# Layer 0 feed-forward: halves swapped by DMA, first pass ahead of the context relay, one output product a tile

## Chip, cores and metric

The kernel runs on one core of one Trainium2 chip. The metric is the device time of one execution in microseconds (us), the median of several runs.

## The reference, cut to what matters

Two adaptive-layernorm layers over 2048 tokens of 128 channels. The change sits in layer 0's feed-forward, in the residual behind it, and in the start of layer 1's attention.

```python
# layer 0: x = x + ga * causal_attention(h); then
h = _layernorm(x) * (1 + cb) + sb
gf = _global_net(h.mean(tokens))              # three small layers, sigmoid: one scalar
out = h
for _ in range(3):                            # NUM_CYCLES
    tf = _coupling_net(out)                   # 128 -> 128 -> 64 -> 32 -> 1, gelu between, sigmoid
    coupling = 0.1 + adaptive_range * (0.7 * gf + 0.3 * tf - 0.5) * 2.0
    out = out + coupling * _twist(out)        # o_r,o_i,p_r,p_i -> p_r,-p_i,-o_r,o_i
x = x + gb * out
# layer 1: h = _layernorm(x) * (1 + ca) + sa; full attention over 2048 keys, scores through
# sps_pro (score times a band factor) before the softmax; then a routed expert layer
```

## The kernel before

Features lie on the partitions and tokens run along the free axis, in four chunks of 512 (`chunk_of(r, u)`: half r = 1 holds chunks 0 and 1, half r = 0 holds chunks 2 and 3). Every engine has its own instruction list, written by hand; engines meet through semaphores, and an engine that waits holds up everything behind the wait in its list.

**Feed-forward.** The state of pass `cyc` is `ybuf[:, cyc]`. `twisted` on PE (TensorE) multiplies chunk k by a signed permutation, `fetch_twisted` on ACT (ScalarE) copies the result to `vT`. Each pass runs `layer1` to `layer4` on PE with `gelu1` to `gelu3` and a tanh on ACT between them, half 1 running about half a pass ahead of half 0. DVE (VectorE) then makes `coupling` = th * cpl_b + cpl_a (for half 0 ACT does this, line 630), multiplies it by `vT` (line 997) and adds the state (line 1000). Since the twist of the new state is the old twist minus coupling times the old state, `lose` keeps `vT` up to date on DVE. `context_layer` 0 to 2 is the relay for `gf`: a PE product of one column, an ACT function, three times over, after the mean of all four chunks is known. PE has `pe.wait_ge(wvp_ready, 1)` after the relay and only then starts layer 3 of pass 0; ACT has `act.wait_ge(scalars_ready, 1)` at the same point. `stay_warm` issues products that nobody reads.

**Output.** `output_state(g)` adds, per 128-token tile, the residual (through the identity) and the last state (through `gb0_diag`, the gate on a diagonal); `output_gain(g)` adds the last gain through `gb0_diag`. So a tile takes three products that turn features back to tokens. DVE takes layernorm statistics from PSUM (`residual_stats`), POOL (GpSimd) the reciprocal root (`ln_rstd`, line 427), ACT copies the residual to `xres` (`save_residual`, line 651), DVE normalizes from that copy (`residual_norm`, line 811), and POOL adds `add1_row` to `xres` (line 479).

**Start of layer 1's attention.** `first_norm` (PE) turns a chunk, `first_norm_affine` (ACT, line 527) fetches it, `kv_job` (PE) and `fetch_kv` (ACT, lines 674 and 677) make k, v and q chunks in the order of `KV_JOBS`. `early_scores` (line 1483) makes the first query tile's 2048 scores in two halves; ACT fetches each (line 660); DVE's `bands(0)` puts the band factor on them and takes their maximum (line 1116); POOL scales it (line 484); ACT exponentiates (line 703); PE turns the probabilities (`turn`, line 1520) and weighs values (line 1529). From the second query tile on the work repeats every 8.8 us.

Of the kernel before, what the change touches and what calls it, by code (L numbers as in the profile page):

```python
# [5 lines left out]
P = 128  # L6
C = 512
TPC = C // P

ALU = mybir.AluOpType  # L10
# [24 lines left out]
def build(nc, x, Wq, bq, Wk, bk, Wv, bv, cn_w1, cn_b1, cn_w2, cn_b2, cn_w3, cn_b3, cn_w4, cn_b4,  # L35
# [6 lines left out]
    assert D == P and H2 == 64 and H3 == 32 and T == 16  # L42
    SCALE0 = float(D) ** -0.5
    SCALE1 = float(HEAD_DIM_L1) ** -0.5

    with ExitStack() as ctx:
# [10 lines left out]
        yT_last = ybuf[:, 2, :]  # L57
# [7 lines left out]
        twist = sb("twist", [P, P])  # L65
# [25 lines left out]
        gb0_diag = sb("gb0_diag", [P, P])  # L91
# [28 lines left out]
        cpl_b = sb("cpl_b", [P, 1])  # L120
        wqkv1 = sb("wqkv1", [P, 3, P])
# [19 lines left out]
        rstd = sb("rstd", [P, 4 * T])  # L141
        nrm = sb("nrm", [P, G, TPC, P])
# [15 lines left out]
        max1 = sb("max1", [P, 2])  # L158
        minus_unit = sb("minus_unit", [P, 1])
# [10 lines left out]
        cpl = band[:, 0:2, :].rearrange("p b t -> p (b t)").bitcast(F32).rearrange("p (r u t) -> p r u t", r=2, u=2)  # L170
        gain = band[:, 2:4, :].rearrange("p b t -> p (b t)").bitcast(F32).rearrange("p (r u t) -> p r u t", r=2, u=2)
        loss = sign[:, 0, :, :].rearrange("p b t -> p (b t)").bitcast(F32).rearrange("p (r u t) -> p r u t", r=2, u=2)
# [91 lines left out]
        tw_psum = sem("tw_psum")  # L264
        tw_ready = sem("tw_ready")
# [3 lines left out]
        cpl_ready = sem("cpl_ready")  # L269
        cpl_lost = sem("cpl_lost")  # L270
        scalars_ready = sem("scalars_ready")
        res_saved = sem("res_saved")
        gain_ready = sem("gain_ready")
# [33 lines left out]
        def width(i, c):  # L307
# [5 lines left out]
        KV_JOBS = (("k", 0, 2), ("v", 0, 3), ("q", 0, 0), ("k", 1, 1), ("v", 1, 2), ("k", 2, 3), ("k", 3, 4),  # L313
                   ("v", 2, 5), ("v", 3, 4), ("q", 1, 7), ("q", 2, 6), ("q", 3, 7))
        HALF = 2 * C
        HALVES = S // HALF
        TWIST_BANK = (6, 5, 7, 1)
        CONTEXT_BANK = 7
        FFN_OUT_BANK = (0, 1, 4, 5)
# [38 lines left out]
        def _(sp):  # L358
# [42 lines left out]
        def _(pool):  # L401
# [30 lines left out]
            pool.memset(twist[:, :], 0.0)  # L432
# [5 lines left out]
            for j0, src, sgn in ((0, 64, 1.0), (32, 96, -1.0), (64, 0, -1.0), (96, 32, 1.0)):  # L438
                pool.affine_select(out=twist[:, j0:j0 + 32], in_=twist[:, j0:j0 + 32],
                                   compare_op=ALU.not_equal, fill=sgn, base=-src,  # L440
                                   pattern=[[-1, 32]], channel_multiplier=1)
# [5 lines left out]
            pool.wait_ge(bias_row_ready, 1)  # L447
            for g in range(G):
                pool.wait_ge(norm_ready, g + 1)
# [5 lines left out]
            for g in range(G):  # L455
                ln_rstd(2, g)

# [15 lines left out]
            pool.wait_ge(kv_ready, 3)  # L473
            place_query(0, 0)
            place_query(1, 1)
            pool.wait_ge(wvp_ready, 1)
            for g in range(G):
                pool.wait_ge(norm_ready, 2 * G + g + 1)
                pool.tensor_tensor(xres[:, g * TPC:(g + 1) * TPC, :], xres[:, g * TPC:(g + 1) * TPC, :],
                                   add1_row[:, :].unsqueeze(1).to_broadcast([P, TPC, P]),  # L480
                                   ALU.add).then_inc(res_biased, 1)
# [28 lines left out]
        def _(act):  # L510
# [67 lines left out]
            def fetch_twisted(k):  # L578
                act.wait_ge(tw_psum, k + 1)
                nc.scalar.activation(vT[:, k * C:(k + 1) * C], bank[TWIST_BANK[k]], ACT.Copy).then_inc(tw_ready, 1)  # L580

# [1085 lines left out]
```

## Time and profile before

| | us |
|---|---|
| median of 3 runs | 374.87 (373.23 to 374.94) |
| the profiled execution's own time | 376.04 |
| span of its instructions | 374.2 |
| mean granted TensorE clock, as a share of full speed | 0.991 |
| PE, DVE, ACT, POOL busy | 349.5, 289.2, 233.8, 64.6 |

The profiled execution lies 1.17 us above the median, and 1.84 us of it lie outside the span. Busy shares are averages over stages: in the feed-forward PE waits for ACT and DVE in turn, in layer 1's attention it hardly waits. Positions are us from the start of the span.

### The profile page before, as it was taken

To read this page: it belongs to the slowest core of one execution; us is meant where nothing else is said; L and a number is where in the kernel's file an instruction comes from. 1 tells how busy PE (TensorE), PEld (TensorE's weight loads), DVE (VectorE), ACT (ScalarE), POOL (GpSimd) and SP (SyncE) were. 2 spreads that over 40 slices of the span, in tenths; PEclk is the share of its full clock that TensorE was granted. 3 is DMA by queue.
4 is the path that set the end of the run, shared out by engine and by line. 5 is a ranking of instruction groups with operands and counts; after the bars stand their busy time and mean duration, and the time that the engine had idled before them with its cause. 6 is when DMAs were issued, how large, how long until landed. Compare 5 with 4: busy or idle time off the path is not lost.

```text
span 374.2 us, 5736 instructions
## 1 busy us (share of the span) xinstructions
PE 349.5 (93%) x2039; PEld 248.5 (66%) x2039; DVE 289.2 (77%) x633; ACT 233.8 (62%) x327; POOL 64.6 (17%) x108
## 2 busy tenths in 40 slices
PE   0899999999998999996969999999999999999996
PEld 0576868778783423683537777777777778885655
DVE  3759787677754499674798999899989998639763
ACT  1354434334317587656596888888888888656461
POOL 3470010010001000046023000413242214001000
PEclk9999999999999999999997999999999999999999
DMA  5500000000000000000000000000000000000101
GB/s 171 161 3 2 0 3 1 2 0 2 0 2 0 1 0 2 1 0 2 0 0 2 1 2 0 0 0 0 0 0 0 0 0 2 0 2 1 30 28 57
DMA packets 10101, 4.44 MB, mean 12 GB/s; under 512 B 4056, under 2 KB 9952, under 8 KB 10080
## 3 DMA queue, kind: packets, MB, share of 16 engines
q1 hardware_dynamic: 9360, 4.10, 3.9%
q8 instruction: 12, 0.20, 0.2%
q10 hardware_dynamic: 720, 0.07, 0.2%
q14 instruction: 9, 0.07, 0.1%
HBM read 3.12 MB, written 1.05 MB: 11 GB/s over the span
## 4 chain that ended last, share of the span: by engine, by line
PE 80%; DVE 10%; ACT 7%; DMA 1%; issue 1%; POOL 0%; DVEq 0%
PE b L1529 15%; PE sc L1511 13%; PE b L1316 8%; PE turn L1520 7%; PE sc L1291 7%; PE sc L1570 3%; PE turn L1587 2%; PE b L1587 2%; DVE nrm L811 2%; PE turn L1303 2%; PE sc L1357 2%; PE b L1303 2%; PE turn L1381 2%; PE turn L1264 1%; PE b L1570 1%; DVE ybuf L1000 1%
## 5 line engine op out<-in xcount | busy, mean ns | idle before, releaser
L1529 PE MATMUL b<-v,pT 128*128 128x128 f32 x512 | 64.2, 280 | 0.0
L1529 PEld LDWEIGHTS b<-v,pT 128*128 128x128 f32 x512 | 61.4, 196 | 0.6 <-issue 0.5
L1064 DVE TENSOR_SCALAR band<-scores 128x2048 uint8<-128x2048 f32 (+1 forms) x51 | 56.8, 1170 | 2.7 <-ACT scores L660 2.7
L1511 PE MATMUL sc<-ybuf,qbuf 128*128 128x512 f32 x120 | 54.4, 596 | 0.0
L660 ACT ACTIVATE scores<-sc 128x1024 f32<-128x1024 f32 x32 | 32.7, 1024 | 20.0 <-PE sc L1511 17.0
L1520 PEld LDWEIGHTS turn<-ident,probs 128*128 128x128 f32 x256 | 30.1, 144 | 11.9 <-issue 7.4
L1520 PE MATMUL turn<-ident,probs 128*128 128x128 f32 x256 | 34.3, 278 | 3.3 <-ACT pT L714 1.6
L1316 PE MATMUL b<-v,pT 128*128 128x128 f32 x272 | 36.3, 280 | 1.0 <-DVE pT L907 0.9
L1511 PEld LDWEIGHTS sc<-ybuf,qbuf 128*128 128x128 f32 x120 | 22.1, 193 | 22.8 <-issue 22.8
L714 ACT ACTIVATE pT<-turn 128x1024 f32<-128x1024 f32 x32 | 32.7, 1022 | 6.1 <-PE turn L1520 6.1
L1116 DVE CUSTOM_DVE_ANT_0 probs<-mult,scores 128x2048 f32<-128x2048 uint8 x16 | 36.4, 2274 | 0.0
L1316 PEld LDWEIGHTS b<-v,pT 128*128 128x128 f32 x272 | 32.7, 192 | 4.6 <-DVE pT L907 2.2
L1291 PE MATMUL sc<-ybuf,qT 128*128 128x512 f32 (+3 forms) x80 | 31.9, 531 | 0.7 <-ACT v L539 0.7
L559 ACT ACTIVATE probs<-sc,negmax 128x512 f32<-128x512 f32 (+3 forms) x27 | 16.4, 617 | 25.8 <-DVE negmax L900 20.9
L703 ACT ACTIVATE probs<-probs,negmax 128x2048 f32<-128x2048 f32 x16 | 32.1, 2008 | 0.0
L664 ACT ACTIVATE sign<-scores,edge_bias 128x2048 int8<-128x2048 f32 x15 | 30.1, 2004 | 0.0
L425 POOL TENSOR_SCALAR veps<-mv 128x4 f32<-128x4 f32 x12 | 3.3, 271 | 141.7 <-DVE mv L802 141.7
L484 POOL TENSOR_TENSOR negmax<-max,minus_unit 128x1 f32<-128x1 f32 x16 | 10.4, 650 | 95.4 <-DVE max L1116 95.4
L896 DVE TENSOR_REDUCE mx<-sc 128x1 f32<-128x512 f32 (+3 forms) x36 | 21.5, 619 | 4.6 <-PE sc L1291 3.9
L1291 PEld LDWEIGHTS sc<-ybuf,qT 128*128 128x128 f32 x80 | 14.4, 190 | 15.2 <-issue 13.9
L811 DVE TENSOR_SCALAR nrm<-xres,mv,rstd 128x128 f32<-128x128 f32 x48 | 15.9, 411 | 3.3 <-POOL rstd L427 1.8
L763 ACT ACTIVATE probs<-scores 128x512 f32<-128x512 f32 x16 | 10.0, 628 | 11.2 <-DVE scores L1173 11.2
(271 smaller groups left out, 607.4 us busy)
## 6 DMA issues: line engine op xcount, KB each, us to landing
xres<-in_L_attn_x SPq DMA_DIRECT2D x4, 256.0 KB, 7.9
out<-xres SPq DMA_DIRECT2D x4, 256.0 KB, 2.3
wmod<-in_L_wmod SPq DMA_DIRECT2D x2, 192.0 KB, 5.5
wmod<-in_L_wmod SPq DMA_DIRECT2D x1, 384.0 KB, 7.9
wfc_raw<-in_L_ffn_w_fc SPq DMA_DIRECT2D x4, 64.0 KB
wpr_raw<-in_L_ffn_w_proj SPq DMA_DIRECT2D x1, 256.0 KB
wqkv<-in_L_attn_W_qkv SPq DMA_DIRECT2D x1, 192.0 KB, 4.3
wqkv_raw<-in_L_attn_Wq SPq DMA_DIRECT2D x1, 64.0 KB, 3.3
```

The source lines that it names most:

```text
L660: nc.scalar.activation(scores[:, u, h * HALF:(h + 1) * HALF], sc4[:, 2 * h:2 * h + 2, :] .rearrange("p b t -> p (b t)"), ACT.Copy).then_in ...
L664: return nc.scalar.activation(top8[u], scores[:, u, :], ACT.Sign, bias=edge_bias[:, 1:2], scale=SCALE1)
L703: nc.scalar.activation(probs[:, u, :], probs[:, u, :], ACT.Exp, bias=negmax1[:, u:u + 1], scale=BAND_UNIT * SCALE1, accum_out=rsum1[:, u:u ...
L714: nc.scalar.activation(pT[:, 2 * h:2 * h + 2, :, :].rearrange("p c t q -> p (c t q)"), turn2[:, :, :].rearrange("p b t -> p (b t)"), ACT.C ...
L811: last = nc.vector.tensor_scalar(nrm[:, n % G, t, :], xres[:, g * TPC + t, :], mv[:, k, 0:1], rstd[:, k:k + 1], ALU.subtract, ALU.mult)
L1064: last = nc.vector.tensor_scalar(steps8[:, k, a:b], scores[:, u, a:b], BAND_EDGES[k] / SCALE1, float(BAND_FLIPS[k]), ALU.is_ge, ALU.mult)
L1116: nc.vector.tensor_tensor_reduce(out=probs[:, u, :], in0=mult8, in1=s, scale=1.0, scalar=-3.0e38, op0=ALU.mult, op1=ALU.max, accum_out=max ...
L1291: last = mm(bank[q % SRING][:, 0:w], qT[:, i * P:(i + 1) * P], kT[:, c * C:c * C + w], start=True, stop=not diagonal)
L1316: last = mm(bank[7][:, 0:P], pT[:, q % 2, b, :], v[:, k, :], start=(k == 0), stop=(k == i))
L1511: last = mm(bank[c], qbuf[:, u, :], kT[:, c * C:(c + 1) * C], start=True, stop=True)
L1520: last = tr(turn2[:, k // TPC, k % TPC * P:(k % TPC + 1) * P], probs[:, u, h * HALF + k * P:h * HALF + (k + 1) * P], ident[:, :])
L1529: last = mm(bank[6 + u][:, 0:P], pT[:, k // TPC, k % TPC, :], v[:, k, :], start=(k == 0), stop=(k == T - 1))
```

## The change

The twist becomes a half swap: two SP-queue DMAs a chunk (`swap_halves`) copy partitions 64 to 127 of the state onto partitions 0 to 63 of `vT` and the reverse, again for each new state, and the signs move into the per-partition scalar `step_signed`. `twisted`, `fetch_twisted`, `lose`, ACT's line 630 and `coupling` go. A state step is two DVE instructions: (th + cpl_a) * vT, then that times `step_signed` plus the state. In exchange DVE makes a few one-column constants in `net_weights`, and `gb0_diag` goes.

Pass 0 of half 1 runs through `layer4` before the relay; the relay comes between `layer4(1, 0)` and `layer2(0, 0)`. The `wvp` products move ahead of it. `stay_warm` falls from 3 and 2 products a pass to 2 and 1.

For the output, DVE scales the state by the gate (`scale_state`, four instructions) while the last pass runs, adds the last gain to it, and PE adds residual and state: two products a tile. Chunks 0 and 1 are normalized by ACT straight from PSUM (with `shift1` from POOL), chunks 2 and 3 by DVE from PSUM; DVE then writes `xres` with `add1_row` added (`save_residual`), and POOL's four additions go. `KV_JOBS` is reordered to q and k first, v last. `bands(0)` is taken in halves (`first_bands`), each with its own maximum.

```diff
+            def swap_halves(cyc, n):
+                a, b = slice(0, P // 2), slice(P // 2, P)
+                t = slice(n * C, (n + 1) * C)
+                sp.dma_start(vT[a, t], ybuf[b, cyc, t]).then_inc(swap_ready[n], 16)
+                sp.dma_start(vT[b, t], ybuf[a, cyc, t]).then_inc(swap_ready[n], 16)
+            for n in range(G):
+                sp.wait_ge(side_ready, QKV_JOBS + n + 1)
+                swap_halves(0, n)
+            for cyc in range(1, CYCLES):
+                for r in (1, 0):
+                    for u in range(2):
+                        sp.wait_ge(y_ready[r], cyc * 2 + (u + 1))
+                        swap_halves(cyc, chunk_of(r, u))
...
-                nc.vector.tensor_scalar(gb0_diag[:, :], ident[:, :], gb0_col[:, :], None, ALU.mult)
...
-                nc.vector.tensor_scalar(cpl_b[:, :], arange[:, :], 0.3, None, ALU.mult)
+                nc.vector.tensor_tensor(swap_sign[:, :], half_sign[:, 0:1], half_sign[:, 1:2], ALU.mult)
+                link(nc.vector.tensor_scalar(step_raw[:, :], arange[:, :], 0.3, None, ALU.mult))
+                link(nc.vector.scalar_tensor_tensor(out=step_abs[:, :], in0=step_raw[:, :], scalar=-1.0,
+                                                    in1=step_raw[:, :], op0=ALU.mult, op1=ALU.max))
+                link(nc.vector.tensor_scalar(step_tiny[:, :], step_abs[:, :], 1e-20, 1e-20, ALU.is_lt, ALU.mult))
+                link(nc.vector.tensor_tensor(cpl_b[:, :], step_raw[:, :], step_tiny[:, :], ALU.add))
+                nc.vector.reciprocal(step_inv[:, :], cpl_b[:, :])
+                link(nc.vector.tensor_tensor(step_signed[:, :], cpl_b[:, :], swap_sign[:, :], ALU.mult))
+                nc.vector.tensor_tensor(last_step[:, :], step_signed[:, :], gb0_col[:, :], ALU.mult)
...
+            def coupled(r, u, cyc):
+                n = chunk_of(r, u)
                 dve.wait_ge(th_ready[r], cyc * 2 + (u + 1))
+                dve.wait_ge(swap_ready[n], 32 * (cyc + 1))
+                return nc.vector.scalar_tensor_tensor(out=gain[:, r, u, :], in0=th[:, r, u, :], scalar=cpl_a[:, :],
+                                                      in1=vT[:, n * C:(n + 1) * C], op0=ALU.add, op1=ALU.mult)
...
+                link(coupled(r, u, cyc))
+                nc.vector.scalar_tensor_tensor(out=state(cyc + 1, k), in0=gain[:, r, u, :], scalar=step_signed[:, :],
+                                               in1=state(cyc, k), op0=ALU.mult, op1=ALU.add).then_inc(y_ready[r], 1)
...
+            residual_stats(1)
+            last_gain(2)
+            last_gain(3)
+            residual_stats(2)
+            residual_stats(3)
+            dve.wait_ge(wvp_ready, 1)
+            residual_norm(2)
+            residual_norm(3)
+            for g in (2, 3, 0, 1):
+                save_residual(g)
...
+            residual_norm(0)
+            residual_norm(1)
             first_norm_affine(0)
+            fetch_kv(0)
             first_norm_affine(1)
+            fetch_kv(1)
+            fetch_kv(2)
+            first_norm_affine(2)
+            fetch_scores(0, 0, 0)
+            first_norm_affine(3)
             fetch_kv(3)
             fetch_kv(4)
+            fetch_scores(0, 0, 1)
             fetch_kv(5)
             fetch_kv(6)
...
+            fetch_kv(7)
+            exponentiate(0, 0)
+            fetch_kv(8)
+            fetch_kv(9)
             act.wait_ge(s1_ready, 2 * HALVES)
             top_sign(1).then_inc(signs_ready, 1)
+            fetch_kv(10)
+            fetch_kv(11)
...
             def turn(j, u, h, first=False):
                 if h == 0:
                     pe.wait_ge(exp1_done, j + 1)
+                if first and h == 0:
+                    pe.wait_ge(kv_ready, len(KV_JOBS))
```

The order on PE from the end of layer 0's attention to the start of pass 0's layer 3 (`w1s` is layer 1, `w2s` layer 2, `w3s` layer 3, `w4b` layer 4; `ctx_mean` and `g_a` are the relay; `nrm` is the turn of the last chunk), before:

```order
L1362 MATMUL b<-ybuf,twist 128x512
L1362 MATMUL turn<-ybuf,twist 128x512
L1357 MATMUL sc<-ybuf,w1s 128x512 x2
L1362 MATMUL b<-ybuf,twist 128x512
L1248 MATMUL turn<-ident,nrm 128x128 x4
L1362 MATMUL sc<-ybuf,twist 128x512
L1357 MATMUL sc<-ybuf,w1s 128x512
L1381 MATMUL turn<-scores,w2s 64x512 x2
L1397 MATMUL b<-ctx_mean,g1s 64x1
L1357 MATMUL sc<-ybuf,w1s 128x512
L1397 MATMUL b<-g_a,g2s 32x1
```

The same place on PE of the changed kernel:

```order
L1375 MATMUL sc<-ybuf,w1s 128x512 x2
L1407 MATMUL b<-wproj,wvT 128x128
L1408 MATMUL b<-wproj,bv_b 128x128
L1382 MATMUL turn<-scores,w2s 64x512 x2
L1375 MATMUL sc<-ybuf,w1s 128x512
L1387 MATMUL turn<-a,w3s 64x512
L1266 MATMUL turn<-ident,nrm 128x128 x4
L1392 MATMUL sc<-a,w4b 128x512 x2
L1375 MATMUL sc<-ybuf,w1s 128x512
L1398 MATMUL b<-ctx_mean,g1s 64x1
L1398 MATMUL b<-g_a,g2s 32x1
```

The four twists are gone, and layers 1 to 4 of half 1 stand ahead of the relay; before, layer 3 came behind it.

ACT around the first exponential of layer 1 (`scores` fetched from PSUM, `sign` the top band step of query tile 1, `probs` the exponential, `v` and `qT` fetches of `KV_JOBS`, `pT` fetched turned probabilities), before:

```order
L674 ACTIVATE v<-turn 128x512 x2
L677 ACTIVATE qT<-b,bqkv 128x512 x2
L660 ACTIVATE scores<-sc 128x1024 x2
L664 ACTIVATE sign<-scores,edge_bias 128x2048
L677 ACTIVATE qT<-b,bqkv 128x512
L703 ACTIVATE probs,rsum<-probs,negmax 128x2048
L660 ACTIVATE scores<-sc 128x1024 x2
L714 ACTIVATE pT<-turn 128x1024
```

The same place on ACT of the changed kernel:

```order
L686 ACTIVATE qT<-b,bqkv 128x512 x2
L669 ACTIVATE scores<-sc 128x1024 x2
L686 ACTIVATE qT<-b,bqkv 128x512
L708 ACTIVATE probs,rsum<-probs,negmax 128x2048
L683 ACTIVATE v<-turn 128x512 x2
L673 ACTIVATE sign<-scores,edge_bias 128x2048
L683 ACTIVATE v<-b 128x512 x2
L669 ACTIVATE scores<-sc 128x1024 x2
L719 ACTIVATE pT<-turn 128x1024
```

The exponential has moved ahead of the sign, and four v fetches now stand between it and the next fetch of scores.

## Rows read from the trace of the kernel before

**Rows 1.** Chain that ended last, 100 to 215 us: start, us, engine and work.

```profile
111.72 0.86 PE b L1362 x2
...
114.09 1.28 ACT L584
...
132.26 0.70 DVE ybuf L1000
...
144.56 0.70 DVE ybuf L1000
...
169.88 3.43 DVE nrm L811 x4
...
195.65 1.97 PE turn L1520 x8
197.62 3.41 PE b L1529 x16
...
205.72 1.79 PE b L1529 x16
```

**Rows 2.** ACT in the relay, timeline: start, us, work, idle before and its releaser.

```profile
122.59 0.24 ACT L616 ACTIVATE g_a<-b,gb2s 32x1 f32<-32x1 f32 x1
123.29 0.26 ACT L619 ACTIVATE g_th<-b,gb3h 128x1 f32<-128x1 f32 x1 [0.47 <-PE b L1397]
```

**Rows 3.** Groups by shape, 108 to 196 us: busy us, mean ns, idle before.

```profile
L660 ACT ACTIVATE scores<-sc 128x1024 f32<-128x1024 f32 x6 | 6.0, 1022 | 4.7 <-PE sc L1483 3.0 <-PE sc L1511 1.7
...
L427 POOL TENSOR_TENSOR rstd<-veps,neghalf 128x4 f32<-128x4 f32 x5 | 5.2, 1038 | 0.4
...
L630 ACT ACTIVATE band<-scores,cpl_a,cpl_b 128x512 f32<-128x512 f32 x6 | 4.9, 813 | 0.2
...
L664 ACT ACTIVATE sign<-scores,edge_bias 128x2048 int8<-128x2048 f32 x2 | 4.0, 2008 | 0.0
...
L527 ACT ACTIVATE ybuf<-b,modc,modp 128x512 f32<-128x512 f32 x4 | 3.1, 775 | 4.3 <-PE b L1248 4.3
...
L677 ACT ACTIVATE ybuf<-sc,bqkv 128x512 f32<-128x512 f32 x3 | 2.1, 686 | 1.2 <-PE sc L1458 1.2
```

**Rows 4.** PE timeline: layer 4 of the last pass, early scores, first turn.

```profile
154.41 1.13 PE L1391 MATMUL b<-a,w4b 32*128 32x512 f32 x4
...
178.28 1.98 PE L1483 MATMUL sc<-ybuf,qbuf 128*128 128x512 f32 x4 [0.78 <-ACT ybuf L677]
...
192.91 1.09 PE L1520 MATMUL turn<-ident,probs 128*128 128x128 f32 x8 [1.42 <-ACT probs L703]
```

**Rows 5.** DVE timeline: last residual statistics, first tile's maximum.

```profile
166.95 0.38 DVE L802 BATCH_NORM_AGGREGATE mv<-st 128x2 f32<-128x6 f32 x4
...
186.07 2.29 DVE L1116 CUSTOM_DVE_ANT_0 probs<-mult,scores 128x2048 f32<-128x2048 uint8 x1
```

**Rows 6.** The tile nrm, 150 to 176 us: ns min/median/max, first and last start.

```profile
L811 DVE TENSOR_SCALAR nrm<-xres,mv,rstd x16: 314/341/1311, 160.6 to 173.0; 128x128 f32<-128x128 f32 x16
```

**Rows 7.** POOL timeline: residual additions, first maximum scaled.

```profile
169.23 3.72 POOL L479 TENSOR_TENSOR xres<-xres,add_row 128x512 f32<-128x512 f32 x3
...
188.45 1.12 POOL L484 TENSOR_TENSOR negmax<-max,minus_unit 128x1 f32<-128x1 f32 x1 [7.83 <-DVE max L1116]
```

**Rows 8.** Stretches: us, busy us of five engines, granted clock, DMA.

```profile
172.00:184.00 12.00, 9.78 (x37) 5.43 (x38) 6.40 (x11) 6.78 (x11) 2.51 (x3) 1.00 0.00 1
...
196.00:198.00 2.00, 2.00 (x11) 2.00 (x10) 2.00 (x4) 1.83 (x2) 1.39 (x2) 0.50 0.00 0
```

**Rows 9.** Chain that ended last, 26 to 50 us, in layer 0's attention.

```profile
27.73 0.17 DVE gcol_mag L831
...
37.29 1.38 PE b L1316 x10
```

**Rows 10.** DMA issues: count, KB each, median us from issue to landing.

```profile
xres<-in_L_attn_x SPq DMA_DIRECT2D x4, 256.0 KB, 7.9
out<-xres SPq DMA_DIRECT2D x4, 256.0 KB, 2.3
```

More of the change, by code:

```diff
@@ new lines, in scale_state @@
+            def scale_state(r):
+                dve.wait_ge(y_ready[r], 2 * CYCLES)
+                for u in range(2):
+                    n = chunk_of(r, u)
+                    nc.vector.tensor_scalar(state(0, n), state(CYCLES - 1, n), gb0_col[:, :], None, ALU.mult)\
+                      .then_inc(scaled_ready, 1)
+            for cyc in range(CYCLES - 1):
+                for r in (1, 0):
+                    for u in range(2):
+                        couple(r, u, cyc)
+            scale_state(1)
@@ L1412, in stay_warm @@
                     mm(bank[b][:, 0:P], ident[:, :], ident[:, :], start=True, stop=True)
-            with pe.Fori(0, CYCLES - 1) as cyc:
+            pe.wait_ge(wv1T_ready, 1)
+            layer1(1, 0, 0)
+            layer1(1, 1, 0)
+            mm(bank[WVP_BANK][:, 0:P], wvT1[:, :], wproj1[:, :], start=True, stop=True)
+            mm(bank[WVP_BANK][:, P:2 * P], bv1_b[:, :], wproj1[:, :], start=True, stop=True).then_inc(wvp_psum, 1)
+            layer2(1, 0)
+            pe.wait_ge(wmoe_ready, 1)
+            layer1(0, 0, 0)
+            layer3(1, 0)
+            side_job(T + 3)
+            layer4(1, 0)
+            pe.wait_ge(side_ready, QKV_JOBS + G)
+            layer1(0, 1, 0)
+            for k in range(3):
+                context_layer(k)
+            pe.wait_ge(wvp_ready, 1)
+            layer2(0, 0)
+            layer3(0, 0)
+            layer1(1, 0, 1)
+            layer4(0, 0)
+            layer1(1, 1, 1)
+            layer1(0, 0, 1)
+            layer2(1, 1)
+            layer1(0, 1, 1)
+            for cyc in range(1, CYCLES - 1):
                 layer3(1, cyc)
@@ L1476, in first_norm, with early_scores @@
                     pe.wait_ge(lnT_ready, g - 1)
-                ln_transpose(2 * G + g, bank[6 + g % 2]).then_inc(lnT_psum, 1)
-            def early_scores(h, n):
-                pe.wait_ge(kv_ready, n)
+                pe.wait_ge(*((norm_ready, 2 * G + g + 1) if g < 2 else (late_norm_ready, g - 1)))
+                for t in range(TPC):
+                    last = tr(bank[6 + g % 2][:, t * P:(t + 1) * P], nrm[:, g, t, :], ident[:, :])
+                last.then_inc(lnT_psum, 1)
+            def early_scores(h):
+                pe.wait_ge(kv_ready, 3 + 2 * h)
+                if h == 1:
+                    pe.wait_ge(res_saved, 2)
                 for c in range(2 * h, 2 * h + 2):
@@ L1516, in turn @@
                     pe.wait_ge(exp1_done, j + 1)
-                if not (first and h == 0):
+                if first and h == 0:
+                    pe.wait_ge(kv_ready, len(KV_JOBS))
+                else:
                     pe.wait_ge(p1T_ready, j * HALVES + h)
```

357 lines of the change are left out of this document (145 added, 212 removed).

## Prediction, made before the run

> **What bounds the kernel now.** I read the chain that ended last first, since it gives the places where the end is set, then each engine's timeline there, then the groups by shape for prices, then the stretches for the granted clock. The reader is to see four marks on the chain. PE leaves layer 0's attention at 111.7, where the first twist starts; half 0's first new state of pass 0 is written at 132.26 + 0.70 = 132.96, that of pass 1 at 144.56 + 0.70 = 145.26; and PE starts the second half of the first turn at 195.65 [rows 1]. Between the last two lies the end of the residual statistics, 166.95 + 0.38 = 167.33 [rows 5]. So the segments are 21.3, 12.3, 22.1 and 28.3 us. No engine is busy throughout: PE, ACT and DVE hand the work to each other. From 195.65 on the chain is PE work almost alone, and the change leaves that work as it is; whatever reaches that mark earlier ends earlier by as much.
>
> Prices: a 512-column product on PE with its hop takes about 1.1 (1.13 in [rows 4]); a 512-column function on ACT 0.7 to 0.8, a 1024-column fetch 1.02, a 2048-column pass 2.0 [rows 3]; a DVE step over 512 columns with two tensors 0.70 [rows 1].
>
> **Layer 0's attention, where the change costs.** Around 27 to 37 us DVE stands on the chain, and PE waits for it until 37.29 [rows 9]; behind that PE works nearly without a gap up to 111.7, so time lost here is not won back. `net_weights` gets eight one-column instructions in place of one. A linked one is 0.17 with a 0.02 hop [rows 9]; five are linked (5 x 0.19), three cost about 0.07 each by the starts of their like, less 0.07 for the one they replace and 0.2 for `gb0_diag`. Sum **+0.9**; bounds +0.3 (if PE had other reasons to be late) and +1.2. The moved POOL work and its wait for all four norms cost nothing: the additions follow a chain of POOL work that ends later than the last norm anyway, and their first reader comes microseconds on.
>
> **The start of the feed-forward.** Before, ACT fetches two twists and then loads its function table, 1.28 us on the chain [rows 1]. Now ACT has nothing between its last exponential and gelu, so the load falls into the time in which ACT waits for PE. "ScalarE: Activation LUTs", section "What ACT_TABLE_LOAD costs", in the Trainium skill prices such a switch at about 1.28 for the load and 1.38 for a drain; here the row has 1.28 and the gelu behind it starts 0.01 later, so no drain shows, and by the page the sum below would end 1.4 us earlier, at 365.2.
>
> Step by step from 111.7, with the prices above: layer 1 of half 1's two chunks and the second gelu to 114.15; layer 2 to 115.2; gelu 115.9; layer 3, behind `layer1(0, 0)`, 117.05; gelu 117.8; ACT's fetch of the last turned chunk, queued behind that gelu, 118.5 (0.78, [rows 3]); DVE's sum of that chunk 119.25; `layer1(0, 1)` 120.3; gelu 121.0. Now the relay, 0.70 a step from ACT start to ACT start (122.59 to 123.29, [rows 2]): the last one-column product leaves PE at 122.0. PE's list has it ahead of `layer2(0, 0)`, so half 0 waits for the relay though it needs none of its result: layer 2 to 123.15, gelu 123.9, layer 3 124.95, gelu 125.7, layer 4 126.9 (behind half 1's next layer 1), tanh 127.6, two DVE steps 129.05. Half 1's states, which do need the relay, are written by 126.1. So 17.3 in place of 21.3: **-3.9**.
>
> **A pass.** Half 0's state waits for its tanh. Before, ACT's line 630 (0.81, [rows 3]) and two DVE steps followed it; now two DVE steps. The shorter `stay_warm` gives 0.06, since layer 4 waits for gelu in either case. `lose` (DVE) lay beside PE's work and gives nothing. 12.3 becomes 11.4: **-0.9**, state of pass 1 at 140.45. It applies once here; the first and the last pass are in the segments around it.
>
> **The swaps.** Each chunk's DMAs are issued when its state is written, on an SP queue that has nothing else to do then, and read when the next tanh of that chunk is there, 9 to 10 us later (that is the pass less the two DVE steps). No row has a copy inside SBUF. The nearest are 2.3 us for a 256 KB store and 7.9 for a 256 KB load amid the crowd at the start [rows 10]; two halves of 128 KB make one of these. I take 3, nearer to the quiet row, with a second issue behind the first; even 7.9 is hidden. Cost 0; it begins to cost beyond 9 us, three times over.
>
> **The last pass and the output.** Before, layer 4 of half 0 waited for the sixteen products of `output_state(0)` until 154.41 [rows 4], 9.15 after the state at 145.26. Now only four products, 0.9 us, stand there, and they fit beside the gelu that layer 4 needs anyway: 8.15 after 140.45 is 148.6; tanh of half 0 at 150.4 and 151.05. Half 1's tanh (6.3 after the state) gives its two gains by 148.9 and 150.25; the scaling by the gate is done before. PE finishes tile group 0 at 150.5 and 1 at 152.4; DVE's statistics (1.3 a group) end at 151.9 and 153.7; then its two gains for half 0 (2.8), which wait behind the statistics in DVE's list, to 156.45; the last two statistics to 159.05. From the state 18.6 in place of 22.1: **-3.5**.
>
> **Norm and first scores.** Before, DVE's last norm took 3.43 from 169.88 [rows 1], beside POOL's additions, 3.72 [rows 7]; its instructions ran up to 1311 ns against a median of 341 [rows 6]. So the overlap cost 2.3, and it is gone. But that does not make the new chain, which runs over ACT: POOL's root for group 1 (1.04, [rows 3], and three small steps) starts at 154.1, ACT normalizes group 1 in four instructions (I take 1.25 a group; bounds 1.1 and 1.6, around DVE's 4 x 0.34, [rows 6]) to 157.2, then `first_norm_affine` 0.78 and the q chunk (product 1.0, fetch 0.69), the second affine 0.78, k (1.0 and 0.69): 162.3. `early_scores(0)` 1.9 [rows 4], its fetch 1.02, affine 0.78, k (1.05, 0.69): 167.8. `early_scores(1)` 1.9 and fetch: 170.8, where before it started at 178.28 [rows 4]. `first_bands(1)`: four steps of 0.62, three of 0.45 over a quarter of the width, the maximum 1.2 (half of 2.29, [rows 5]), one more reduction 0.35: 176.2. POOL 1.1 (1.12, [rows 7]), exponential 2.0: 179.3. Before, the turn followed the exponential at once, at 192.91 [rows 4]. Now ACT's list has four v fetches (0.6 each), the sign (2.0, [rows 3]), and then two score fetches, 1.9, before it can fetch a turn, and PE's first turn itself waits for all twelve jobs: first turn 183.65, its fetch to 186.45, second half of the turn at **186.5**. So 13.6 is gained up to the exponential and 4.4 given back behind it: 27.4 from the statistics in place of 28.3, **-0.9**.
>
> **The clock.** Around 196 to 198 the granted clock is 0.50 [rows 8], the lower level of 1.2 GHz; there the eight turns took 1.97, and sixteen weigh rows 3.41 where 1.79 is usual [rows 1], about 3 us lost with the scores behind them. PE had waited 1.42 before the first turn [rows 4], and somewhat longer from its end, 194.0, to 195.65 [rows 1, 4]. In the changed kernel I count waits of 1.15 and 1.9 at the same two places. That is alike, so I keep the loss in the sum.
>
> **Sum.** +0.9 - 3.9 - 0.9 - 3.5 - 0.9 = -8.3. The span 374.2 becomes 365.9, the profiled execution's own 376.04 becomes 367.7; the median of the runs lies 1.17 below that execution, so 374.87 - 8.3 = **366.6**.
>
> **Rivals.** (1) No fall of the clock at the first turn: the waits are a little shorter or lie otherwise, and the 2.9 comes on top: **363.7**. For it: with 9.78 busy of 12 us the clock stayed at 1.00 [rows 8]. (2) The clock falls a second time, in the relay: from 120.3 to 123.9 PE has by my steps one layer 2 and three one-column products, some 1.3 us of work, and less `stay_warm` later. A fall costs about what it cost at 196, 2.6 to 2.9: **369.3**. Against it: before, the relay shared PE with other products and so shows nothing of such a stretch. [...] (3) The other side: the swaps land late. Each pass then waits for them; with a lag L the loss is 3(L - 9), and the kernel is slower than before beyond L = 9 + 8.3/3, some 11.8; at L = 13 it gives **378.6**. Only a lag half as long again as the slowest row would do it. (4) No change: the gain at the statistics is eaten behind them, because the orders of ACT's fetches and PE's jobs meet waits that I missed (they already eat 4.4), another 8 us: **374.5**.
>
> **Chances.** Forecast 0.43, (1) 0.28, (2) 0.17, (4) 0.07, (3) 0.05. The range reaches from below (1), 362.0 (ACT's four norms at their lower bound, POOL unhindered at the first maximum, PE late for other reasons at 37: about 1.7 together), to 370.5 (above (2), with the upper bounds). Both ends of the range are faster than before; within 0.5% of 374.87, about what a measurement of this kernel can tell from no change, lies (4) alone. Faster 0.88, same 0.07, slower 0.05.
>
> **What would show it.** Right: no twist, no table load on the chain after 104; half 0's states at about 130, 141.4 (with the 0.9); waits of DVE on DMA none; the last statistics at 160; `early_scores(1)` at 169; the turn's second half at 187.4, and PE without gaps from there. Wrong: a DVE step in the passes released by a swap; a stretch at 0.50 in the feed-forward; PE gaps between 187 and the end; the attention ending at 111.7 as before, which would make the first term wrong.

## The result, and the profile after

The changed kernel took **373.59 us** (median of 21 runs, 371.74 to 377.37) against 374.90 of the kernel before beside it: a ratio of 0.9949 (0.9931 to 0.9966). The forecast was 366.6. The direction was right; of 8.3 us 1.3 came.

The first profiled execution (377.37) lay 3.8 us above the median, so the changed kernel was profiled once more; that execution (373.88, span 371.7) is the one read below, and the first serves only where it is named. Its chain of work that ended last, start, us, engine and work, with the marks that answer to [rows 1]:

```profile
114.02 1.09 PE b L1334 x8
115.10 1.72 PE sc L1375 x4
...
125.58 0.38 PE b L1398 x2
125.96 1.65 PE turn L1382 x4
127.63 0.70 ACT a L606
...
128.37 1.96 PE turn L1387 x2
130.34 2.01 PE sc L1375 x2
132.34 1.47 PE b L1392 x4
...
135.30 0.76 DVE ybuf L1009
...
146.79 0.76 DVE ybuf L1009
...
163.33 1.52 POOL rstd L447
...
165.16 1.51 ACT nrm L660 x4
...
177.65 2.00 PE sc L1503 x4
...
187.28 2.10 ACT probs L708 x2
...
196.00 1.09 PE turn L1540 x8
197.09 1.79 PE b L1549 x16
```

The last residual statistics of the same execution (DVE's timeline), which answer to [rows 5]:

```profile
166.12 0.38 DVE L811 BATCH_NORM_AGGREGATE mv<-st 128x2 f32<-128x6 f32 x4
```

The reader sees the five marks again (attention left, half 0's states of passes 0 and 1, last statistics, second half of the first turn), and that from 125.96 on products with 512 columns take about 2.0 where 1.05 to 1.1 is usual [rows 4]. Stretches of the same execution, columns as in [rows 8], say why (the granted clock is the third number from the right):

```profile
24.00:28.00 4.00, 4.00 (x11) 2.19 (x10) 1.35 (x4) 1.36 (x3) 2.41 (x2) 0.60 0.04 4
120.00:126.00 6.00, 4.39 (x20) 1.75 (x20) 1.17 (x4) 4.17 (x9) 0.00 (x0) 1.00 0.19 44
126.00:132.00 6.00, 5.22 (x8) 0.88 (x8) 3.50 (x7) 1.62 (x3) 0.00 (x0) 0.52 0.33 77
132.00:136.00 4.00, 2.81 (x7) 0.80 (x6) 1.45 (x3) 2.53 (x4) 0.00 (x0) 0.87 0.08 18
...
196.00:198.00 2.00, 2.00 (x18) 2.00 (x19) 2.00 (x3) 2.00 (x2) 1.77 (x2) 1.00 0.00 0
```

The clock is near its lower level (0.50, 1.2 GHz) at two new places, 24 to 28 us and in the relay, and in this execution not at the first turn, where before it was 0.50 [rows 8]. In the first profiled execution (mean clock 0.977) it fell at the first turn too, behind the same wait of 1.59 us that PE has there in the one read here:

```profile
197.75 1.93 PE L1540 MATMUL turn<-ident,probs 128*128 128x128 f32 x8 [1.59 <-ACT pT L719]
```

The profiles of three experiments below (POOL's selection later, the small norm steps on DVE, every swap twice; mean clocks 0.977 to 0.982) have that fall as well, those at 0.986 and above do not. The segments follow beside the predicted ones, and beside an execution with no fall of the clock anywhere (the run with nine spare products, below):

| segment | before | predicted | after | no fall |
|---|---|---|---|---|
| start to PE's leaving layer 0's attention | 111.7 | 112.6 | 115.1 | 113.45 |
| to half 0's state of pass 0 | 21.3 | 17.3 | 20.96 | 18.14 |
| to its state of pass 1 | 12.3 | 11.4 | 11.49 | 11.5 |
| to the end of the residual statistics | 22.1 | 18.6 | 18.95 | 18.95 |
| to the second half of the first turn | 28.3 | 27.4 | 29.50 | 29.51 |
| to the end of the span | 178.55 | 178.55 | 175.7 | 175.66 |
| span | 374.2 | 365.9 | 371.7 | 367.2 |

Each timed run carries its span and its mean granted clock, and these fall into levels:

| mean clock | span before (22 runs beside the first experiments) | span after (21 runs) |
|---|---|---|
| 0.999 to 1.000 | 371.3 (5 runs) | none |
| 0.995 | 372.6 to 373.0 (5) | none |
| 0.990 to 0.991 | 373.9 to 374.5 (9) | 369.6 to 370.2 (7) |
| 0.986 | 375.7 to 376.2 (3) | 371.3 to 371.9 (13) |
| 0.977 | none | 375.1 (1) |

At equal clock the change takes some 4.5 us off the span (medians 374.2 to 369.8 and 376.0 to 371.5). In the time itself it is 4.1 to 4.2, since the part outside the span grows from 1.8 to 2.2; what causes that was not tried. The medians show 1.3, since the median of the kernel before (374.90) is by its time that of a run at 0.995 and the median of the changed kernel that of a run at 0.986; a level is worth 1.3 to 1.8 us.

### The profile page after: what moved, and what is told of

Its sections match the earlier page's. It is cut to its first block, busy times and chain, and to the rows that moved or that the text cites. A ratio compares the mean times of both kernels' runs of the same rounds, so it can differ in the third digit from the quotient of the medians.

```text
span 375.1 us, 5626 instructions
## 1 busy us (share of the span) xinstructions
PE 346.5 (92%) x1985; PEld 242.0 (65%) x1985; DVE 282.3 (75%) x627; ACT 227.4 (61%) x321; POOL 61.6 (16%) x106
## 3 DMA queue, kind: packets, MB, share of 16 engines
HBM read 3.12 MB, written 1.05 MB: 11 GB/s over the span
## 4 chain that ended last, share of the span: by engine, by line
PE 77%; DVE 9%; ACT 8%; POOL 2%; issue 1%; DMA 1%
PE b L1549 15%; PE sc L1529 12%; PE b L1334 8%; PE turn L1540 7%; PE sc L1309 7%; PE sc L1375 3%; PE sc L1589 3%; PE turn L1606 2%; PE b L1606 2%; PE turn L1382 2%; PE turn L1321 2%; PE b L1321 2%; PE turn L1387 2%; PE turn L1282 1%; DVE st L807 1%; DVE nrm L820 1%
## 5 line engine op out<-in xcount | busy, mean ns | idle before, releaser
L1118 DVE CUSTOM_DVE_ANT_0 probs<-mult,scores 128x2048 f32<-128x2048 uint8 x15 | 34.1, 2272 | 0.0
L505 POOL TENSOR_TENSOR negmax<-max,minus_unit 128x1 f32<-128x1 f32 x16 | 10.3, 647 | 94.5 <-DVE max L1118 88.7
L1000 DVE SCALAR_TENSOR_TENSOR band<-scores,cpl_a,qT 128x512 f32<-128x512 f32 x12 | 8.9, 746 | 15.6 <-ACT scores L616 15.5
```

The source lines that it names most:

```text
L1118: nc.vector.tensor_tensor_reduce(out=probs[:, u, :], in0=mult8, in1=s, scale=1.0, scalar=-3.0e38, op0=ALU.mult, op1=ALU.max, accum_out=max ...
```

## Experiments

The theory: the clock falls in the relay and at 24 us, which takes some 4.5 us out of the gain of a run that has both; the rest is a mis-sized norm stage and constants. Rivals: the waits themselves are the loss and the clock only marks them; the swaps; the orders of ACT's and PE's lists. Each ratio compares the run's kernel with the kernel before, measured beside it; a median also moves with the clock levels of its runs, so spans at equal mean clock and stretches of the profiles carry the argument. A profile is of one execution.

**The changed kernel once more** (no edit).

> The changed kernel unaltered, for a second profile. Theory: most of the missing gain lies in the relay of pass 0, where the granted clock falls to 0.50 (rival 2 of the prediction): this profile shows a stretch near 0.50 between 122 and 140 again, while the stretch from 24 to 28 us, which was at 0.60 in the first profile, is back at 1.00, since the other runs of this kernel are 2 to 5 us shorter than that one. Rival: the loss at 24 us belongs to the kernel (it comes again, with layer 0's attention left 3.4 us later than before), and the relay's fall does not repeat.

373.88; these are the rows above. The relay's fall came again, as the theory had it, but so did the one at 24 us: there the rival was right, it is no trait of the first execution alone. The mean clock does not tell which falls a run had: this execution has 0.986 with both, and two runs below (constants later, spare products at 22.5 us) were profiled at 0.986 with a longer fall in the relay alone.

**Constants later.**

```diff
+            def step_constants():
...
                 if i == 3:
                     net_weights()
+                if i == T - 2:
+                    step_constants()
```

> The changed kernel with the eight step constants of net_weights moved from layer 0's fourth query tile to its last but one, where DVE waits for PE anyway. Theory: the attention ends 0.9 earlier and the kernel takes 372.7. Rival: the 0.9 is not on the path (PE waits at 37 us for something else), 373.6.

372.78 (10 runs), ratio 0.9942 (0.9912 to 0.9971). The chain of this kernel has the constants again at their new place:

```profile
104.02 0.07 DVE swap_sign L893
...
105.02 0.16 DVE last_step L901
```

So the move shifted 1.15 us from 37 to 104; the choice of place was wrong, and the run says little of the price. Its profile has no fall at 24 us, so it left the attention at 113.1, only 0.35 earlier than the other executions without that fall (113.45).

**Constants in the middle.**

```diff
+            def step_constants():
...
                 if i == 3:
                     net_weights()
+                if i == 8:
+                    step_constants()
```

> The changed kernel with the eight step constants of net_weights moved to layer 0's query tile 8, in the middle of the stretch in which PE sets the pace, rather than to its last but one as in the run before (there they stood on the chain at 104 for 1.1 us). Theory: at both other places they are on the path; here DVE has time, and the time from PE's wait at about 40 us to the end of the attention stays as before while the 0.9 is gone: 372.7, against 373.6. Rival: DVE has no slack anywhere in the attention and the 0.9 appears here too, 373.6.

372.83 (10 runs, 0.995 down to 0.977 in clock), ratio 0.9907 (0.9859 to 0.9954). The attention ends at 114.0 with the fall at 24 us present (0.64), 1.1 under 115.1; at a mean clock of 0.986 the span of its one run is 370.6 against 371.5. The theory holds: the constants cost 1.1 at 37 us and nothing at tile 8. Unforeseen: in its profile the clock did not fall in the relay, although nothing there was edited:

```profile
114.03 1.72 PE sc L1379 x4
...
131.40 0.76 DVE ybuf L1013
```

Half 0's state came 18.13 behind the attention here, with the same waits of PE in the relay, where with the fall it came 20.96 behind.

**POOL's selection later.**

```diff
+            pool.wait_ge(bias_row_ready, 1)
+            pool.wait_ge(norm_ready, G)
             pool.affine_select(out=expert_sel[:, :, :, :], in_=expert_sel[:, :, :, :],
...
-            pool.wait_ge(bias_row_ready, 1)
-            pool.wait_ge(norm_ready, G)
```

> The changed kernel with POOL's selection for expert_sel issued behind its wait for layer 0's four norms instead of ahead of it. In both profiles of the changed kernel this selection (0.66 us) runs at 20.3 to 21.0 beside DVE's norm instructions, two of which take 1.02 and 0.82 us where one did before the change; PE then waits 0.80 us at 22.5 and the granted clock is 0.60 from 24 to 28. Theory: DVE's twelve norm instructions take 3.6 us again instead of 4.1, PE's wait is at most 0.3, the clock stays at 1.00 there, layer 0's attention ends at about 112.7 instead of 115.1, and the kernel takes 371.2 instead of 373.6. Rival: the clock falls there anyway (PE's one-column products at 20 us give it too little to do): 373.1.

371.29 (5 runs), ratio 0.9885 (0.983 to 0.994). The tile `nrm`, 16.5 to 22.5 us (ns min/median/max, first and last start), of the changed kernel:

```profile
L820 DVE TENSOR_SCALAR nrm<-xres,mv,rstd x12: 333/344/1020, 17.2 to 21.0; 128x128 f32<-128x128 f32 x12
```

and of this one:

```profile
L819 DVE TENSOR_SCALAR nrm<-xres,mv,rstd x12: 334/341/1021, 17.3 to 20.6; 128x128 f32<-128x128 f32 x12
```

DVE ends 0.5 earlier relative to its start, and the attention 0.4 earlier; at 0.990 the span is 369.1 instead of 369.8. But PE's wait at 22 us, which is for ACT, stayed at 0.80, and the clock was 0.67 from 24 to 28 here too. The collision of POOL and DVE costs half a microsecond; it is not what brings the clock down.

**Spare products at 22.5 us.**

```diff
                     transpose_probs(i, c)
+                if i == 0:
+                    for _ in range(4):
+                        mm(bank[3][:, 0:P], ident[:, :], ident[:, :], start=True, stop=True)
```

> The changed kernel with four spare 128-column products on PE in its wait at 22.5 us (0.80 us, behind the transpose of the first query tile's probabilities), nothing else. Theory: the fall of the clock from 24 to 28 is brought about by that wait and goes; the attention ends 1.8 earlier; runs at a mean clock of 0.986 become runs at 0.990, 371.9 in the median. Rival: the fall comes anyway from the one-column products ahead of it, 373.6 or, for the spare work, 373.9.

371.82 (10 runs), ratio 0.9918 (0.9879 to 0.9956). Stretches of its profile:

```profile
24.00:28.00 4.00, 4.00 (x21) 2.40 (x20) 1.95 (x6) 2.05 (x4) 2.46 (x3) 1.00 0.04 4
...
126.00:132.00 6.00, 5.89 (x8) 1.30 (x8) 2.25 (x4) 1.43 (x3) 0.00 (x0) 0.50 0.38 89
```

At 24 us the clock stays at 1.00 and the attention ends 1.6 earlier (113.46). The relay's fall is still there, and in this execution it lasts into the next pass, whose segment takes 12.18 instead of 11.49. The median came where the theory put it, though the runs did not all move from 0.986 to 0.990: they lie from 0.977 to 0.995.

**Spare products in the relay**, 23 of them.

```diff
-            for k in range(3):
-                context_layer(k)
+            context_layer(0)
+            stay_warm(0, 4)
+            context_layer(1)
+            stay_warm(0, 3)
+            context_layer(2)
             pe.wait_ge(wvp_ready, 1)
             layer2(0, 0)
+            stay_warm(0, 6)
             layer3(0, 0)
...
             layer1(1, 1, 1)
+            stay_warm(0, 10)
             layer1(0, 0, 1)
```

> The changed kernel with 23 spare 128-column products on PE in the waits of pass 0 (4 and 3 between the context layers, 6 before layer 3 of half 0, 10 before layer 1 of the next pass). Theory (the clock fell because PE had little work in the relay): the stretch from 120 to 140 stays at 1.00, the time from PE's first layer 1 to half 0's first state shrinks from 21.1 to about 18 us, and the kernel comes to 370.1, 3.5 under the 373.6 of the changed kernel. Rival (the waits are the loss and the clock only shows them): within 0.5 of 373.6. Second rival: the spare products delay the relay, 374 or more.

372.48 (10 runs), ratio 0.9908 (0.9871 to 0.9945). Its relay:

```profile
126.00:132.00 6.00, 6.00 (x31) 2.96 (x29) 3.50 (x7) 2.23 (x4) 0.00 (x0) 1.00 0.21 48
```

No run lay under 0.995, where no run of the changed kernel was above 0.991: the fall there depends on PE's idle time. But half 0's state came 19.6 behind the attention, not 18: the spare products outlast the waits and eat half of what they save, so the second rival has its part.

**Layer 2 of half 0 inside the relay.**

```diff
-            for k in range(3):
-                context_layer(k)
+            context_layer(0)
+            layer2(0, 0)
+            context_layer(1)
+            context_layer(2)
             pe.wait_ge(wvp_ready, 1)
-            layer2(0, 0)
```

> The changed kernel with layer 2 of half 0 issued between the first and the second context layer instead of behind the third. Theory of the clock: PE's wait there falls from 1.05 to some 0.3 us and half 0 runs 1.8 us ahead; with the fall of the clock gone as well 370.5, with it still there 372. Rival (the relay bounds half 1 and half 0 has slack): 373.6 or, since the relay is 0.4 later, 374.

371.32 (7 runs), ratio 0.991 (0.9865 to 0.9954). In its profile the clock stays at 1.00 in the relay, with real work in place of spare work, but two of the seven runs lie at 0.986 and 0.977, so it does not hold it each time. Yet half 0's state comes 18.8 behind the attention, and half 1's first 14.3 instead of 13.4: the product delays the relay's next column, which half 1 needs. Both readings have a part.

**Spare products sized to the waits**, nine of them.

```diff
+            context_layer(0)
+            stay_warm(0, 2)
+            context_layer(1)
+            stay_warm(0, 1)
+            context_layer(2)
...
+            stay_warm(0, 2)
             layer3(0, 0)
...
+            stay_warm(0, 4)
             layer1(0, 0, 1)
```

> The changed kernel with nine spare 128-column products in the same four waits of pass 0 as in the run with 23, sized to fit them (2, 1, 2 and 4; a spare one takes 0.27 there, the waits are 0.71, 0.34, 0.78 and 1.30). Theory: the fall of the clock in the relay is gone as with 23 (no run under a mean clock of 0.990, where 20 of 21 runs of the changed kernel had 0.986 to 0.991), half 0's first state comes 18.3 after the attention's end instead of 21.1, and the kernel takes 370.7, 2.9 less than 373.6. Rival: nine are too few, the clock falls as before, 373.6.

369.26 (4 runs), ratio 0.988 (0.9812 to 0.9949). Its chain, with the marks in the table's last column:

```profile
113.45 1.72 PE sc L1375 x4
...
126.11 1.07 PE turn L1387 x2
...
130.83 0.76 DVE ybuf L1009
...
142.33 0.76 DVE ybuf L1009
...
191.54 1.09 PE turn L1545 x8
```

Three of four runs have a mean clock of 0.999 to 1.000 and a span of 366.9 to 367.2: 4.1 to 4.4 us under the kernel before at full clock. Layer 3 takes 1.07 again instead of 1.96, and half 0's state comes 2.8 earlier than with the fall (18.14 against 20.96). That is the price of the relay's fall. The rival that the waits alone are the loss is out, best by the run with the constants at tile 8: there the relay and its waits were as in the changed kernel, the clock held, and the segment took 18.13, the same as here. So the nine products cost nothing, and they hold the clock nearly always: with spare products in the relay (this run, the one with 23 and the last one) 19 of 20 executions had a mean clock of 0.995 or more, in the changed kernel and its variants with the relay as it is 11 of 75.

The start's fall was absent too, which these products, 100 us later, can't have caused. PE's wait at 22.5 us tells the two cases apart, first in the changed kernel, then here:

```profile
23.19 1.51 PE L1282 MATMUL turn<-ybuf,wqkvT 128*128 128x512 f32 x2 [0.79 <-ACT ybuf L548]
```

```profile
23.22 1.12 PE L1282 MATMUL turn<-ybuf,wqkvT 128*128 128x512 f32 x2 [0.27 <-ACT ybuf L548]
```

The eight profiles with a wait of 0.79 or 0.80 there have 0.57 to 0.67 from 24 to 28; the two with 0.26 and 0.27 (this run and constants later) have 1.00, as have the two in which spare products fill it. In the two with the short wait PE reached it 0.6 us later, since its eight products from 16.7 on took 1.92 us, not 1.20 as in the execution read above. One profile (layer 2 of half 0 inside the relay) is a case of its own: no wait there, 0.82.

**The small norm steps on DVE.**

```diff
-                    pool.tensor_scalar(minus_mean[:, d], mv[:, s, 0], -1.0, None, ALU.mult)
-                ln_rstd(2, g)
...
+            def small_steps(g):
...
+                nc.vector.tensor_scalar(minus_mean[:, d], mv[:, s, 0], -1.0, None, ALU.mult)
+                nc.vector.tensor_scalar(veps[:, s], mv[:, s, 1], LN_EPS, None, ALU.add).then_inc(small_ready, 1)
...
             residual_stats(0)
+            small_steps(0)
             residual_stats(1)
+            small_steps(1)
```

> The changed kernel with the negated mean and the variance plus epsilon of tile groups 0 and 1 computed by DVE behind its statistics (two short instructions a group) instead of POOL, which keeps only the root and the shift. Theory (POOL's short instructions, 0.74 + 0.59 + 1.51 us beside DVE's gains, made the norm stage 2 us longer than predicted): the shift of group 1 is ready about 1.6 us earlier against the statistics, the second half of the first turn starts 28.0 behind the last statistics instead of 29.5, and the kernel takes 372.1 instead of 373.6. Rival (the path there goes over PE's products and ACT's own order, not over the root): 373.6, with PE's first transposed group waiting for something else.

370.31 (4 runs), ratio 0.9833 (0.9756 to 0.9911). First comes POOL's timeline in the changed kernel, group 0 and then group 1, which runs beside DVE's gains for half 0 (160.99 to 163.95):

```profile
159.38 0.24 POOL L479 TENSOR_SCALAR minus_mean<-mv 128x4 f32<-128x4 f32 x1 [41.07 <-DVE mv L811]
159.68 0.23 POOL L445 TENSOR_SCALAR veps<-mv 128x4 f32<-128x4 f32 x1
159.99 1.04 POOL L447 TENSOR_TENSOR rstd<-veps,neghalf 128x4 f32<-128x4 f32 x1
...
161.85 0.74 POOL L479 TENSOR_SCALAR minus_mean<-mv 128x4 f32<-128x4 f32 x1
162.65 0.59 POOL L445 TENSOR_SCALAR veps<-mv 128x4 f32<-128x4 f32 x1
163.33 1.51 POOL L447 TENSOR_TENSOR rstd<-veps,neghalf 128x4 f32<-128x4 f32 x1
```

The same instructions on four elements a partition take 0.24 and 0.23 alone and 0.74 and 0.59 beside DVE's instructions with two tensors from SBUF. "SBUF — State Buffer" in the Trainium skill, section "Who interferes with whom", says that a VectorE instruction with two SBUF inputs contends with a GpSimd instruction that reads SBUF; these rows agree. Here the shift of group 1 is ready 2.4 behind its statistics instead of 4.0:

```profile
161.40 1.44 POOL L480 TENSOR_TENSOR rstd<-veps,neghalf 128x4 f32<-128x4 f32 x1 [0.50 <-DVE veps L1061]
162.92 0.56 POOL L485 TENSOR_TENSOR shift<-minus_mean,rstd 128x4 f32<-128x4 f32 x1
```

The second half of the turn starts 27.6 behind the last statistics (166.77 to 194.38) instead of 29.5, and at a mean clock of 0.986 the span of its one run is 369.8 instead of 371.5. The theory holds.

**ACT's order behind the exponential.**

```diff
-            fetch_kv(8)
-            fetch_kv(9)
+            for n in range(8, len(KV_JOBS)):
+                fetch_kv(n)
             act.wait_ge(s1_ready, 2 * HALVES)
             top_sign(1).then_inc(signs_ready, 1)
-            fetch_kv(10)
-            fetch_kv(11)
-            attend_act(0, 0, exp=False)
+            fetch_turn(0, 0)
+            for h in range(HALVES):
+                fetch_scores(2, 0, h)
+            act.wait_ge(s1_ready, 3 * HALVES)
+            top_sign(0).then_inc(signs_ready, 1)
+            fetch_turn(0, 1)
```

> The changed kernel with ACT's list behind the first exponential in another order: all four v fetches, then the sign of tile 1, then the fetch of the first half turn, and only then the two score fetches of tile 2. Theory (the 4.4 us that the prediction gives back lie in this order): the second half of the first turn starts 1.9 us earlier, 27.6 behind the last residual statistics instead of 29.5, PE works without a gap from there, and the kernel takes 371.7 instead of 373.6. Rival: the sign of tile 1 is 1 us later, so DVE's next maximum and the second exponential come late and PE waits for them at the second turn: 373.6 or more.

371.37 (4 runs), ratio 0.9861 (0.9794 to 0.9929). The chain behind the first turn:

```profile
196.34 1.84 ACT scores L669 x2
198.20 2.00 ACT sign L673
200.21 0.91 ACT pT L730
201.12 2.00 ACT probs L708 x2
203.16 1.09 PE turn L1548 x8
```

Measured from the last statistics (168.25), the second half of the first turn (196.39) comes 1.4 earlier (28.1), but the second turn, which now waits for its exponential, only 0.7 (34.9 against 35.65). The rival's wait appears and takes half; at 0.991 the span of its two runs is 368.9 and 369.5 against 369.8. By these two runs the order is worth about half a microsecond.

**Every swap twice.**

```diff
-                sp.dma_start(vT[a, t], ybuf[b, cyc, t]).then_inc(swap_ready[n], 16)
-                sp.dma_start(vT[b, t], ybuf[a, cyc, t]).then_inc(swap_ready[n], 16)
+                for dst in (spare, vT):
+                    sp.dma_start(dst[a, t], ybuf[b, cyc, t]).then_inc(swap_ready[n], 16)
+                    sp.dma_start(dst[b, t], ybuf[a, cyc, t]).then_inc(swap_ready[n], 16)
...
-                dve.wait_ge(swap_ready[n], 32 * (cyc + 1))
+                dve.wait_ge(swap_ready[n], 64 * (cyc + 1))
```

> The changed kernel with every swap issued twice, once into a spare tile and then into the right one, and DVE waiting for all four: twice the bytes and twice the issues on SP's queue. Theory (the swaps land 2.3 us behind their issue, half 0's are read some 8 us behind the state, so they cost nothing): no wait of DVE on a DMA, 373.6 within 0.5. Rival (rival 3 of the prediction: they are near their bound): slower by 3 times whatever the second pair adds, 377 with 1.1 of issues.

373.29 (10 runs), ratio 0.9936 (0.9893 to 0.9979): no change against 373.59; at 0.990 to 0.991 its spans are 369.5 to 369.7. One run without any loss of clock (1.000) had a span of 366.9. The DMA issues of the changed kernel follow (`qT` is the profile's name for `vT`, which is the same tile), and DVE's longest waits in this one from 112 to 165 us (in total, times, longest), none of them on a DMA:

```profile
qT<-ybuf SPq DMA_DIRECT2D x24, 128.0 KB, 2.3
```

```profile
DVE band L1002 <- ACT scores L618: 15.5, 3, 7.1
DVE cpl_a L991 <- ACT g_th L636: 3.1, 1, 3.1
```

**All together**: nine spare products in the relay, four at 22.5 us, constants at tile 8, small steps on DVE, ACT's new order.

> The changed kernel with all the edits together that took time off: nine spare products in the relay and four at 22.5, the step constants at query tile 8, the small steps of the norm on DVE, and ACT's new order behind the first exponential. Theory, from the runs so far: 373.6 less 2.9 (relay), 1.0 (constants), 1.5 (small steps), 0.5 (ACT's order) and, where the spare products at 22.5 hold the clock, 1.2 on the mean: 366.5, or 367.7 without the last. Rival (the gains meet the same waits and do not add): 369.

**365.96** (6 runs, 365.70 to 367.73), ratio 0.9776 (0.9727 to 0.9824). Five of six runs are at 0.998 to 1.000. Its chain:

```profile
112.29 1.72 PE sc L1400 x4
...
129.67 0.76 DVE ybuf L1023
...
194.17 1.09 PE turn L1570 x8
```

The gains add (366.5 was expected): the attention is left at 112.3, half 0's state comes 18.1 later, the second turn 33.0 behind the last statistics instead of 35.65. This beats both kernels, by 8.8 (374.75 beside it) and 7.6 us.

## Why the prediction was wrong, step by step

**The clock: the step that failed.** The prediction kept the fall at the first turn in the sum and gave a fall in the relay 0.17; the one stretch with waits that it had rows of kept the clock, with 9.78 us of work in 12 [rows 8]. By its own steps PE had only some 1.3 us of work from 120.3 to 123.9. But that stretch is no such case: of its 2.2 us of waits 1.44 belong to one wait that began ahead of it, and the other is the 0.78 in [rows 4], and from 178.28 on PE is busy. The line of the first:

```profile
173.44 0.63 PE L1248 MATMUL b<-ident,nrm 128*128 128x128 f32 x4 [1.58 <-DVE nrm L811]
```

In the relay PE has waits of 0.37, 0.71 and 0.34 around one-column products ahead of 126, where the clock falls, and two more (0.78 and 1.30) behind it. All 21 runs of the changed kernel have a mean clock at least two levels down. The price of the relay's fall is 2.8 us up to half 0's first state, by the runs with nine spare products and with the constants at tile 8; that PE's idle time brings it about is shown by the spare products. Which waits exactly tip the clock stays open, since it held in 11 of 75 executions with the relay unedited. The Trainium skill ("TensorE: Matmul & The Clock Gate", "HAM oscillation — how this bites in real kernels") describes a kernel that loses the clock at every wait for a DMA, waits of several us that are longer than the bursts of work between them. The waits in this relay are for ACT and DVE and at most 1.30 us long, so this case lies outside that example.

The fall at the first turn did not come in the execution read here (178.55 became 175.7): rival 1's gain of 2.9 and rival 2's loss met in one execution, as two cases that I had priced as exclusive. In the first profiled execution both falls came. Also, the 1.17 us from the profiled execution to the median were carried over as if they were fixed; they are mostly a step between clock levels (0.991 to 0.995), and the execution read here lies only 0.29 above the median of its kernel.

**Attention, +0.9.** Mis-sized and short of a part: 3.4 came. The constants cost 1.1, by the run that moved them to tile 8. A fall of the clock from 24 to 28 us, which no step foresaw, costs 1.6, by the run that filled PE's wait ahead of it. And POOL, which has less to do ahead of `expert_sel`, now selects while DVE normalizes: 0.4 to 0.5. The last 0.2 or so were not traced. The prediction's "costs nothing" for the moved POOL work looked only at who waits for POOL, not at whom POOL disturbs.

**Feed-forward, -3.9.** Right in mechanism (no table load or twist on the chain, the fetch, the relay, then half 0); without the fall -3.2. The table load now runs at 107.41, in a wait of ACT. The missing 0.7 is spread over the steps: the last column leaves PE 10.9 behind the attention where 10.3 was worked out, a DVE step takes 0.76 instead of 0.70. The 365.2 that the prediction set beside its sum does not follow from the drain that it cites: the new segment is added up without a load, and the old one is measured, so a drain would change neither.

**A pass, -0.9, and the output, -3.5.** Right: 11.49 against 11.4, 18.95 against 18.6. A tile takes two products, one for the residual and one for the state, as the text on the change says; the one product of the title is that of the state.

**Swaps, 0.** Right: they land in 2.3 (3 was assumed), DVE waits for none, and twice as many change nothing. Rival 3 is out.

**Norm and first scores, -0.9.** Wrong in sign: +1.2. The sum took POOL's root at 1.04 and three small steps, but in the new order these stand beside DVE's gains and take 0.74, 0.59 and 1.51; ACT's four norms take 1.51, where 1.25 was chosen between 1.1 and 1.6. The run with the small steps on DVE gets 1.9 of the 2.1 back. The 4.4 us given back behind the exponential are there, but come to 3.8: from its end to the second half of the first turn it takes 6.6 (189.38 to 196.00), before 2.8. A better order regains half a microsecond, so rival 4's mechanism is there, but small.

Summed from the execution with no fall: 1.75 - 3.2 - 0.8 - 3.15 + 1.2 = -4.2. The runs at full clock agree: 371.3 before, 366.9 to 367.2 with the relay filled, 366.9 in the run with every swap twice. So some 4 of the missing 7 us are terms, of which the norm stage is the largest. Of the rest 1.6 are falls of the clock (4.5 in the execution read here, where the sum kept 2.9), 0.9 is the step to the median, and 0.3 lies outside the span.

## What to carry to other kernels

Sort the runs by their mean granted clock before any term is worked out: the kernel before had four levels of span, 371.3 to 376, and a sum made against one of them carries that level's loss along. When a change takes work off PE or strings waits together, price a fall of the clock at each new wait, and fill the waits with products that just fit: nine gave back 2.8 us, 23 spent half of it again. For each instruction that is moved, ask what it then runs beside (here POOL's beside DVE's) and which of the two takes longer for it, not only who waits for it.

## What was not expected of the hardware

POOL's instructions over four elements a partition took about three times as long (0.23 to 0.59 and 0.24 to 0.74) beside DVE steps with two tensors, and its root went from 1.04 to 1.51. The clock's fall is not settled by the program alone: one unaltered kernel ran at mean clocks from 0.986 to 1.000 (before) and from 0.977 to 0.991 (after), and in the profile with the constants at tile 8 it held in the relay, which that edit does not touch. At the first turn PE waited 1.59 us with the fall and without it.
